# A decoder layer with self attention, cross attention and a mixture of experts: attention operands loaded quad by quad, setup in another order, and the next batch's products between the two chunks of cross queries

## The chip, the cores and the metric

The kernel runs on one core of one Trainium2 chip. The metric is the device time of one execution in microseconds; less is better. One core has five engines with instruction queues of their own: TensorE (PE in the profile; its weight loads are PEld), VectorE (DVE), ScalarE (ACT), GpSimd (POOL) and SyncE (SP, which only issues transfers here). DMA transfers are issued by SP (queue q1) and by POOL (queue q0).

## What is computed

```python
x = x + attn_block(layernorm(x))            # pre-LN self attention (16 heads of 16, causal, T=1024) and a GELU MLP 256-1024-256
x = x + cross_attention(ctx, layernorm(x))  # 154 context keys per batch, masked; Wq, Wk, Wv, Wo
x = x + moe(layernorm(x))                   # 8 experts, top 2, 256-512-256, layernorm per expert, weighted sum
```

x is 4 x 1024 x 256 in float32. All four batches go through the first two lines one after the other; the third line runs once, over the 4096 tokens of all batches.

## The kernel before

**Stages.** A setup block loads and splits the weights and makes the queries, keys and values of batch 0. Then follow four passes of `batch(b, more)`, three of them from a hardware loop (`more` true) and the last one written out (`more` false), and then `moe`: a preparing block, a loop over 72 blocks of 128 rows, and a final transfer that adds two partial sums. Barriers stand between setup, batches and the two parts of `moe`.

**One batch.** Self attention works on 4 quads of 4 heads in two chunks of 512 queries; an order written out by hand (`SELF`) interleaves row maxima (`max`), score tiles (`st`) and the turning of results. Then come the output projection, the MLP in two chunks, the layernorm y3 and the cross queries in two chunks. When `more` is set, the products of the next batch follow here: layernorms y0 and y1 of the next x, values `v`, and eight query and key products (`QK`). Then come cross attention (order `CROSS`, 40 score tiles), the output projection, the layernorm y4, the gate, and the routing of tokens to slots.

**Pieces.** Each query or key product is split into three bf16 pieces: ACT copies it out of PSUM (`piece_one`, L524), DVE subtracts (`left_by_one`, L531), ACT casts the rest (`piece_two`), POOL makes the last (`piece_three`, L539). The buffer `piece` holds two products; ACT may overwrite it only once the transfer of the earlier contents to DRAM has landed. From DRAM the pieces are loaded again, stacked as 96 rows, into `qs` (queries) and `ks` (keys). PE writes these products, the maxima and most transposes into three PSUM banks in turn (`claim`), so a bank that is not drained holds up PE.

**Loads of `qs` and `ks`.** In setup SP loads the stacks of all 16 heads (`stack`, L556 to L569) and only then does the barrier open. In the loop POOL issues 60 loads for the next batch during cross attention (`load_of_next`, L584 and L588), each behind a count of finished score tiles. The cross queries' own 24 loads are issued by SP (L933), and the rows of maxima (`maximum_rows`, L907) go through SP too.

**Residual.** After self attention, x of this batch (`xr`) is loaded again; POOL adds it and the bias `bml` to `res` (L978, L979) while DVE splits the MLP's hidden values (`hidden_low`, L1212).

**Experts.** The float32 weights of the 16 expert matrices are split into a high and a low part. In the last batch POOL makes 6 low parts (L1034), and in the preparing block of `moe` DVE makes the other 10 (L1690).

Of the kernel before, what the change touches and what calls it, by code (L numbers as in the profile page):

```python
# [20 lines left out]
ALU = mybir.AluOpType  # L21
# [10 lines left out]
P = 128  # L32
# [145 lines left out]
N_SUM, N_XSUM = SUM_OF[-1] + 1, XSUM_OF[-1] + 1  # L178
ROWS = [e[1] for e in SELF if e[0] == "row"]
# [17 lines left out]
QKV_STAGES = [(("v", 0), TPC // 2), ("qk", KC * NCH), (("v", 1), TPC // 2), ("qk2", KC * NCH)]  # L197


# [3 lines left out]

FIRST_QKV = first_uses(chunks("y1T", KC) + QKV_STAGES)


def stages(more):

    return ([("attn", banks(SELF))] + chunks("oT", KC) + chunks("proj", TPC // 2) + [("ctx", 2 * KC)]
            + chunks("y2T", KC) + chunks("mlp", TPC // 2)  # L210
            + [(("y3T", 0), KC), (("xq", 0), KC), (("y3T", 1), KC), (("xq", 1), KC)]
            + (chunks("y1T", KC) + QKV_STAGES if more else [])
# [6 lines left out]
EARLY_LOW = 6  # L219

NORMS_QKV = {"y0": 0, "y1": 1}
# [9 lines left out]
def turns(more):  # L231

    return ["oT", "y2T", "y3T"] + ["y1T"] * more + ["xoT", "y4T"]
# [7 lines left out]
def build(nc, ctx, x, ctx_t, mask, wqk, wv, bqk, bv, wp, bp, wfc, bfc, wml, bml, xwq, xwk, xwv, xwo,  # L241
# [23 lines left out]
    def parts(name, shape, at=(None, None)):  # L265
# [28 lines left out]

    tok = place("tok", [P, NT, C], F32)
# [18 lines left out]
    xr, hid, rest2, piece2, ctx_s = overlay(r_at, ("xr", [P, NT, C], F32), ("hid", [P, 3, CH], F32), ("rest2", [P, KC, S2], F32),  # L314
                                            ("piece2", [P, 3, KC, S2], BF16), ("ctx_s", [P, KC, S2W], F32))
    v = place("v", [P, NT, VW], F32)
    un = place("un", [P, 2, CH], F32, at=act_at)
# [20 lines left out]
    raws = overlay(  # L338
        qs_at, *[("raw_" + name, [P, *w[0].shape[1:]], F32) for name, w, _ in split_list])
# [3 lines left out]
    POOL_SPLITS = ("wfc", "wml")  # L343
    raw = {name: r for (name, _, _), r in zip(split_list, raws)}
    mask_u8 = place("mask_u8", [P, NT, S2], U8, at=r_at)
    mask_f = place("mask_f", [P, NT, S2], F32, at=r_at + 2048)
# [12 lines left out]
    xk_dram = nc.dram_tensor("xk_pieces", [P, 3, KC, S2], BF16).ap()  # L359
    y0_dram = nc.dram_tensor("next_residual", [P, NT, C], F32).ap()  # L360

    slots_out, next_in = sem("slots_out"), sem("next_in")
    next_out, xq_out = [sem(f"next_out{n}") for n in range(2 * KC * NCH)], [sem(f"xq_out{n}") for n in range(NCH * KC)]
# [16 lines left out]
    qk_out = [sem(f"qk_out{n}") for n in range(2 * KC)]  # L380
# [9 lines left out]
    res_ready, xa_ready = sem("res_ready"), sem("xa_ready")  # L390
# [77 lines left out]
    def high_parts(act, u0, dst, c):  # L468
        for k in range(KC):
            act.wait_ge(d_full, u0 + k + 1)  # L470
            nc.scalar.copy(dst[0][:, k, cut(c)], psd[:, (u0 + k) % ND, :]).then_inc(hi_done, 1)  # L471
# [1494 lines left out]
```

## Time and profile before

| | us |
|---|---|
| median of 3 runs | 2085.3 |
| lowest and highest | 2080.62 and 2088.29 |
| the profiled execution | 2083.36 |
| its span, first to last instruction | 2081.6 |
| PE busy, share of the span | 1597.3 (77%) |
| DVE busy | 1205.7 (58%) |
| mean granted TensorE clock | 0.882 |

The span is 1.8 us shorter than the same execution's time. Busy time is a sum over stages with different limits: the profile has to be read stage by stage. A batch of the loop takes about 401 us: 155 of self attention, 131 up to cross attention, 84 of cross attention, 31 to its end.

### The profile page before, as it was taken

The page shows a single profiled execution, that of the slowest core. Times are in us where ns is not written, and L with a number is a line of the kernel's source. Part 1 is how long each engine was busy: PE and PEld are TensorE (multiplying, and loading weights), DVE is VectorE, ACT ScalarE, POOL GpSimd, SP SyncE. Part 2 cuts the span into 40 slices and gives each one's busy share as a digit, 9 for nine tenths or more (in the row PEclk, how much of TensorE's full clock was granted, in tenths as well). Part 3 has the DMA queues.
Part 4 walks back from the last instruction along what each step waited for, and adds up shares of the span by engine and source line. Part 5 has one row for each costly group of instructions (what it writes and reads, how often), then busy time and mean ns, then how long its engine had stood idle before and what let it go on. Part 6 is the DMA issues. An engine that isn't in the chain of part 4 may idle for free. (4 is left out here: it accounts for less than half of the span.)

```text
span 2081.6 us, 32781 instructions
## 1 busy us (share of the span) xinstructions
PE 1597.3 (77%) x10699; PEld 1020.5 (49%) x10700; DVE 1205.7 (58%) x2875; ACT 804.3 (39%) x1600; POOL 680.9 (33%) x819
## 2 busy tenths in 40 slices
PE   3169878686998776869977778799875924999992
PEld 2024357534343664344446643443573424888882
DVE  7167565444883754367737443776543473877783
ACT  3026642232465333415644233166432542333331
POOL 6000043433000453410005434000321063877774
PEclk9669999888899998969999889699997957999996
DMA  3920010753000135520010544100305241434346
GB/s 135 149 25 2 2 47 16 166 85 104 1 2 4 52 53 137 89 83 2 2 42 15 98 119 90 55 2 2 105 15 122 92 121 31 65 64 65 62 66 111
DMA packets 99409, 129.89 MB, mean 62 GB/s; under 512 B 37252, under 2 KB 80412, under 8 KB 97332
## 3 DMA queue, kind: packets, MB, share of 16 engines
q1 hardware_dynamic: 69844, 69.45, 15.2%
q0 software_dynamic: 29424, 58.64, 14.2%
q8 instruction: 80, 1.31, 0.3%
q14 instruction: 61, 0.50, 0.1%
HBM read 85.77 MB, written 49.93 MB: 65 GB/s over the span
## 5 line engine op out<-in xcount | busy, mean ns | idle before, releaser
L1053 ACT ACTIVATE probs<-psa 128x512 f32<-128x512 f32 (+3 forms) x928 | 427.8, 516 | 471.1 <-PE psa L1383 282.2
L1180 DVE TENSOR_REDUCE negp<-psd 128x1 f32<-128x512 f32 (+3 forms) x768 | 384.7, 552 | 177.7 <-PE psd L1374 145.7
L1372 PE MATMUL psd<-ks,qs 96*128 96x512 bf16 (+3 forms) x768 | 268.3, 364 | 82.7 <-PEq L401 60.7
L1380 PE MATMUL psa<-qs,ks 98*128 98x512 bf16 (+3 forms) x768 | 251.9, 343 | 20.3 <-DMA qs<-mrow 14.0
L1321 PE MATMUL psv<-probs,v 128*32 128x512 f32 (+4 forms) x2048 | 235.7, 535 | 0.0
L879 POOL CAST mpiece<-negp 128x16 bf16<-128x16 f32 (+1 forms) x48 | 9.7, 202 | 644.4 <-DVE negp L1165 340.6
L1372 PEld LDWEIGHTS psd<-ks,qs 96*128 96x128 bf16 x768 | 77.2, 101 | 255.5 <-DVE negp L1180 135.7
L1185 DVE TENSOR_REDUCE negp<-psd 128x2 f32<-128x308 f32 x256 | 112.8, 474 | 121.4 <-PE psd L1472 119.1
L1380 PEld LDWEIGHTS psa<-qs,ks 98*128 98x128 bf16 x768 | 75.8, 100 | 91.8 <-ACT probs L1053 35.4
L1374 PE MATMUL psd<-hide_q,identb 128*128 128x128 bf16 x512 | 120.7, 239 | 0.0
L471 ACT CAST actT_hi<-psd 128x512 fp32r<-128x512 f32 x96 | 52.9, 588 | 156.9 <-PE psd L465 156.7
L1470 PE MATMUL psd<-xhide_q,identb 128*128 128x308 bf16 x256 | 86.8, 344 | 33.4 <-DMA qs<-xq_pieces 18.2
L1383 PE MATMUL psa<-hide_k,identb 128*128 128x128 bf16 x512 | 110.6, 223 | 0.0
L1143 DVE RECIPROCAL inverse<-psd 128x16 f32<-128x16 f32 x64 | 16.3, 255 | 158.5 <-PE psd L1330 158.5
L493 PE MATMUL psd<-wml_hi,hidT_lo 128*128 128x256 f32 x256 | 78.7, 307 | 37.0 <-DVE hidT_lo L1212 37.0
L1212 DVE TENSOR_TENSOR hidT_lo<-hid,hidT_hi 128x512 fp32r<-128x512 f32 x64 | 81.8, 1297 | 34.5 <-ACT hidT_hi L1084 34.5
L440 POOL TENSOR_SCALAR rstd<-mv 128x4 f32<-128x4 f32 (+1 forms) x32 | 8.4, 264 | 280.7 <-DVE mv L427 280.7
L588 POOL DMA_DIRECT2D qs<-qk_pieces x144 | 73.2, 514 | 63.4 <-PE psa L1479 43.2
L539 POOL TENSOR_TENSOR piece<-rest,piece 128x512 bf16<-128x512 f32 (+1 forms) x56 | 65.1, 1167 | 86.2 <-ACT piece L535 85.7
L418 POOL DMA_INDIRECT moe_slots<-entry,slot x80 | 84.3, 1054 | 23.6 <-issue 23.6
L1586 POOL DMA_INDIRECT y<-moe_tokens,table x77 | 76.5, 993 | 35.3 <-issue 25.1
L1472 PE MATMUL psd<-ks,qs 96*128 96x154 bf16 x512 | 85.7, 256 | 0.0
(280 smaller groups left out, 3969.2 us busy)
## 6 DMA issues: line engine op xcount, KB each, us to landing
qs<-xq_pieces SPq DMA_DIRECT2D x96, 128.0 KB, 6.7
qk_pieces<-piece POOLq DMA_DIRECT2D x24, 384.0 KB, 3.6
ks<-qk_pieces POOLq DMA_DIRECT2D x36, 256.0 KB, 4.8
qs<-qk_pieces POOLq DMA_DIRECT2D x144, 64.0 KB, 2.8
w_raw<-w SPq DMA_DIRECT2D x16, 512.0 KB, 4.5
xq_pieces<-piece POOLq DMA_DIRECT2D x16, 384.0 KB, 6.0
moe_second_sum<-moe_tokens SPq DMA_DIRECT2D x33, 128.0 KB, 2.6
y<-x SPq DMA_DIRECT2D x4, 1024.0 KB, 7.9
```

The lines of the kernel that those rows point to most:

```text
L418: nc.gpsimd.indirect_dma_start(out=slots_dram, out_offset=bass.IndirectOffsetOnAxis(ap=slot[:, j, t:t + 1], axis=0), in_=entry[:, t, j, :] ...
L1053: nc.scalar.activation(probs[:, n % PR, off:], psa[:, n % NA, off:], ACT.Exp, scale=D ** -0.5).then_inc(exp_done, 1)
L1180: nc.vector.tensor_reduce(negp[:, slot_, a // CH, at:at + 1], psd[:, u % ND, 0:b - a], AX.X, ALU.max, negate=True).then_inc(d_free, 1)
L1185: nc.vector.tensor_reduce(negp[:, slot_, 0, at + i0:at + i1], psd[:, u % ND, 0:(i1 - i0) * S2].rearrange("p (i s) -> p i s", s=S2), AX.X, ...
L1212: nc.vector.tensor_tensor(hidT[1][:, f, :], hid[:, n % 3, :], hidT[0][:, f, :].bitcast(F32), ALU.subtract).then_inc(hidT_ready, 1)
L1321: last = nc.tensor.matmul(psv[r * QW:(r + 1) * QW, outs % NV, off:], values[rows, (unit[0] * Q4 + r) * VH:(unit[0] * Q4 + r) * VH + QW], p ...
L1372: last = nc.tensor.matmul(bank[:, 0:bnd - a], qs[0:KS, i // TPC, h, i % TPC * P:(i % TPC + 1) * P], ks[0:KS, h, a:bnd], start=True, stop=n ...
L1374: last = nc.tensor.matmul(bank[:, bnd - a - P:bnd - a], identb[:], hide_q[:], start=False, stop=True)
L1380: last = nc.tensor.matmul(bank[:, off:], ks[0:KSM, h, j * P:(j + 1) * P], qs[0:KSM, c, h, off:], start=True, stop=not diag)
L1383: last = nc.tensor.matmul(bank[:, off:off + P], identb[:], hide_k[:], start=False, stop=True)
L1470: nc.tensor.matmul(bank[:, 0:(i1 - i0) * S2], identb[:], xhide_q[:, i0:i1, :].rearrange("p i s -> p (i s)"), start=True, stop=False)
L1472: last = nc.tensor.matmul(bank[:, (i - i0) * S2:(i - i0 + 1) * S2], qs[0:KS, i // TPC, h, i % TPC * P:(i % TPC + 1) * P], ks2[0:KS, h, 0:S ...
```

## The change

What is done differently, part by part:

1. **Setup.** Two layernorms come before POOL's split of `wfc`, which moves behind the first four pieces; the split of `wml` goes from POOL to DVE; the mask is prepared in DVE's waits; the query and key products come ahead of the values, and `QK` is ordered by half, chunk, then query or key. Only the loads of quad 0 stand ahead of the barrier.
2. **Quads.** SP issues the 18 loads of quads 1, 2 and 3 during self attention, right behind the row of maxima of the quad before. PE waits for `quad_in` at the first maximum of each. In cross attention POOL issues only the 18 loads of the next batch's quad 0, one for every second score tile.
3. **Residual.** `xr` is loaded during self attention; POOL adds `bml` there and writes the sum to DRAM; after the projection an accumulating transfer adds it to `res`.
4. **Middle.** The second half of the MLP's down projection is cut in two around the transposes of y3. Values and the first two products of the next batch stand between the cross queries of chunk 0 and chunk 1, with y1's transposes.
5. **Experts.** All 16 low parts are made by DVE: 8 in the preparing block once POOL has issued its scatters, 8 in the block of the loop, where the first fetches and gathers now stand too.

```diff
+QUAD_LOADS = (1 + NCH) * NTERM
...
-    QK = [(n, c) for n in range(2 * KC) for c in range(NCH)]
+    QK = [(2 * half + which, c) for half in range(KC) for c in range(NCH) for which in range(2)]
...
+    def quad_loads(g):
+
+        n, h = g * Q4 // HH * 2, g * Q4 % HH
+        heads, rows = slice(g * Q4, (g + 1) * Q4), slice(h * D, (h + Q4) * D)
+        loads = [(ks[t * D:(t + 1) * D, heads, :], qk_dram[n + 1, rows, KPIECE[t], :]) for t in range(NTERM)]
+        loads += [(qs[t * D:(t + 1) * D, c, heads, :], qk_dram[n, rows, QPIECE[t], cut(c)]) for t in range(NTERM) for c in range(NCH)]
+        return [(dst, src.rearrange("(h d) t -> d h t", d=D)) for dst, src in loads]
...
-            pieces_out(sp, 0)
-            pieces_out(sp, 1)
-
+            for m in range(EARLY_QK):
+                pieces_out(sp, m)
+            sp.wait_ge(lo_dve, 2)
+            sp.wait_ge(res_ready, NCH)
+            for n in range(2):
+                sp.wait_ge(qk_out[n], NCH * 16)
+            for dst, src in quad_loads(0):
+                sp.dma_start(dst, src).then_inc(stack_in, 16)
+            for m in range(EARLY_QK, len(QK)):
+                pieces_out(sp, m)
             sp.wait_ge(cleared, 3 * 16)
...
                 for g, row in enumerate(ROWS):
                     maximum_rows(g, row)
+                    if row in UNITS[0:2 * (GROUPS - 1):NCH]:
+                        for dst, src in quad_loads(row[0] + 1):
+                            sp.dma_start(dst, src).then_inc(quad_in, 16)
+                    if row == UNITS[-3]:
+                        load_x(sp, xr, b, xr_in)
...
+                def tokens_and_bias(n):
+
+                    if n == ADD_AFTER:
+                        pool.wait_ge(xr_in, 16)
+                        nc.gpsimd.tensor_tensor(xr[:], xr[:], bml_s[:].unsqueeze(1).to_broadcast([P, NT, C]), ALU.add).then_inc(xb_ready, 1)
+                        pool.wait_ge(xb_ready, 1)
+                        pool.dma_start(xb_dram, xr[:]).then_inc(xb_out, 16)
...
+                    pool.dma_start(res[:, part, :], xb_dram[:, part, :], accum_op=ALU.add, max_dma_last_dim=4096).then_inc(xa_in, 16)
                 scatter(range(NT // 2))
 
-                pool.wait_ge(ln_done, NORMS["y2", NCH - 1] + 1)
-                pool.wait_ge(xr_in, 16)
-                pool_once(pool, nc.gpsimd.tensor_tensor(res[:], res[:], xr[:], ALU.add))
-                nc.gpsimd.tensor_tensor(res[:], res[:], bml_s[:].unsqueeze(1).to_broadcast([P, NT, C]), ALU.add).then_inc(xa_ready, 1)
...
+                query_pieces(0)
                 if more:
                     pool.wait_ge(ln_done, NORMS["y1"] + 1)
                     for c in range(NCH):
                         bias_of_next_residual(c)
-                    qkv_pool(pool, 0, len(QK), send=True)
+                    qkv_pool(pool, 0, 1, send=True)
+                query_pieces(1)
+                if more:
+                    qkv_pool(pool, 1, len(QK), send=True)
...
+                loads = {2 * n: load for n, load in enumerate(quad_loads(0), 1)}
...
                 def max_self(bank, unit, r, i, a, bnd):
                     h = unit[0] * Q4 + r
+                    if unit[0] > 0 and unit == UNITS[NCH * unit[0]] and r == 0 and i == unit[1] * TPC and a == 0:
+                        pe.wait_ge(quad_in, unit[0] * QUAD_LOADS * 16)
...
+                down_pair(FIRST["mlp", 1, 0], 0)
+                pe.wait_ge(ln_done, NORMS["y3", 0] + 1)
+                turn(pe, FIRST["y3T", 0], tok, 0)
+                down_pair(FIRST["mlp", 1, 1], 1)
+                queries(0)
+                if more:
+                    pe.wait_ge(ln_done, NORMS["y1"] + 1)
+                    turn(pe, FIRST["y1T", 0], y1, 0)
+                    turned(pe, FIRST["y1T", 0])
                     values_tensor(pe, FIRST, 0)
-                    qk_tensor(pe, FIRST, 0, EARLY_QK)
+                pe.wait_ge(ln_done, NORMS["y3", 1] + 1)
+                turn(pe, FIRST["y3T", 1], tok, 1)
+                if more:
+                    qk_tensor(pe, FIRST, 0, 1)
+                queries(1)
+                if more:
+                    turn(pe, FIRST["y1T", 1], y1, 1)
+                    qk_tensor(pe, FIRST, 1, 2)
+                    turned(pe, FIRST["y1T", 1])
                     values_tensor(pe, FIRST, 1)
-                    qk_tensor(pe, FIRST, EARLY_QK, len(QK))
+                    qk_tensor(pe, FIRST, 2, len(QK))
...
+            dve.wait_ge(slots_sent, 1)
+            for n in LOWS_FIRST:
+                low_of_expert(dve, n)
...
+            for n in range(E, len(EXPERT_LOADS)):
+                low_of_expert(dve, n)
             x_low(0, 0)
...
+            pe.wait_ge(expert_low, len(EXPERT_LOADS))
             up(0, 0, expert[0])
```

## Rows read from the trace of the kernel before

**Rows 1.** Stretch, length; busy PE, PEld, DVE, ACT, POOL; clock, DMA share, GB/s.

```profile
62.00:117.00 55.00, 0.02 (x1) 0.05 (x2) 0.00 (x1) 0.00 (x0) 0.54 (x1) 0.52 1.02 132
117.00:272.00 155.00, 142.84 (x1062) 61.03 (x1063) 102.34 (x218) 87.05 (x200) 3.45 (x17) 0.92 0.01 3
337.00:403.00 66.00, 45.58 (x255) 39.16 (x254) 27.93 (x66) 17.57 (x32) 29.12 (x30) 0.89 0.56 118
403.00:487.00 84.00, 69.50 (x454) 31.56 (x454) 34.16 (x84) 29.30 (x50) 34.50 (x70) 0.88 0.47 86
```

**Rows 2.** Timeline of setup: start, duration, engine (SPq is SP's queue), line, operation.

```profile
55.09 7.38 SPq L569 DMA_DIRECT2D qs<-qk_pieces  x12
...
116.98 0.27 PE L1372 MATMUL psd<-ks,qs 96*128 96x128 bf16 x1 [57.07 <-PEq L401]
```

**Rows 3.** Timeline, DVE: layernorm scalings of 8 tiles, two of setup, one of a batch.

```profile
12.59 6.87 DVE L433 TENSOR_SCALAR y<-y,mv,rstd 128x256 f32<-128x256 f32 x8 [1.92 <-POOL rstd L442]
...
25.02 9.65 DVE L433 TENSOR_SCALAR y<-y,mv,rstd 128x256 f32<-128x256 f32 x8 [0.82 <-POOL rstd L442]
...
316.83 2.68 DVE L433 TENSOR_SCALAR y<-y,mv,rstd 128x256 f32<-128x256 f32 x8 [2.21 <-POOL rstd L442]
```

**Rows 4.** Timeline of batch 0's self attention: the first row's transfer, and maximum 48.

```profile
126.47 1.25 SPq L907 DMA_DIRECT2D qs<-mrow  x2
...
143.44 0.17 DVE L1165 TENSOR_TENSOR negp<-negp 128x16 f32<-128x16 f32 x1
```

**Rows 5.** Timeline: DVE beside POOL's additions, DVE alone, and the final accumulating transfers.

```profile
36.56 0.69 DVE L477 TENSOR_TENSOR actT_lo<-psd,actT_hi 128x512 fp32r<-128x512 f32 x1 [0.16 <-ACT actT_hi L471]
...
34.81 6.16 POOL L607 TENSOR_TENSOR res<-y,bp 128x1024 f32<-128x1024 f32 x2 [0.40 <-POOL four_ident L763]
...
297.13 11.98 DVE L1212 TENSOR_TENSOR hidT_lo<-hid,hidT_hi 128x512 fp32r<-128x512 f32 x5 [0.71 <-ACT hidT_hi L1084]
...
301.31 4.88 POOL L979 TENSOR_TENSOR res<-res,bml 128x2048 f32<-128x2048 f32 x1
...
328.96 0.69 DVE L1212 TENSOR_TENSOR hidT_lo<-hid,hidT_hi 128x512 fp32r<-128x512 f32 x1 [0.71 <-ACT hidT_hi L1084]
...
2055.75 6.55 POOL L1770 DMA_DIRECT2D out<-moe_second_sum  x8 [2.58 <-DMA moe_second_sum<-y_out,table]
```

**Rows 6.** Timeline of the middle of batch 0: last hidden value, pieces, first cross maximum.

```profile
335.93 0.69 DVE L1212 TENSOR_TENSOR hidT_lo<-hid,hidT_hi 128x512 fp32r<-128x512 f32 x1 [0.70 <-ACT hidT_hi L1084]
...
370.18 0.72 POOL L994 DMA_DIRECT2D xq_pieces<-piece  x1 [0.30 <-POOL piece L539]
...
370.83 4.84 POOL L602 TENSOR_TENSOR y<-y,bp 128x1024 f32<-128x1024 f32 x2
...
380.88 1.27 ACT L524 ACTIVATE piece<-psd,bqk 128x512 bf16<-128x512 f32 x2 [11.06 <-DMA xq_pieces<-piece]
...
394.64 0.69 ACT L524 ACTIVATE piece<-psd,bqk 128x512 bf16<-128x512 f32 x1 [8.01 <-DMA qk_pieces<-piece]
...
402.78 7.69 DVE L1185 TENSOR_REDUCE negp<-psd 128x2 f32<-128x308 f32 x16
```

**Rows 7.** PE's waits in cross attention, batch 0, then last batch: total us, times, longest.

```profile
PE psa L1477 <- DMA qs<-mrow: 10.7, 4, 4.5
...
PE psd L1470 <- DMA qs<-xq_pieces: 18.2, 1, 18.2
PE psa L1477 <- DMA qs<-mrow: 2.3, 1, 2.3
```

**Rows 8.** DMA issues of batch 0's cross attention: count, KB each, median us to landing.

```profile
qs<-qk_pieces POOLq DMA_DIRECT2D x46, 64.0 KB, 2.7
```

**Rows 9.** Timeline, DVE: end of the last batch, the preparing block, the first expert block.

```profile
1673.14 9.47 DVE L433 TENSOR_SCALAR tok<-res,mv,rstd 128x256 f32<-128x256 f32 x4 [0.28 <-POOL rstd L442]
...
1707.36 11.43 DVE L1690 TENSOR_TENSOR w_lo<-w_raw,w_hi 128x1024 fp32r<-128x1024 f32 x10
...
1742.51 0.85 DVE L1810 TENSOR_TENSOR xT_lo<-psd,xT_hi 128x256 fp32r<-128x256 f32 x2 [23.71 <-ACT xT_hi L1783]
```

More of the change, by code:

```diff
@@ L178 @@
 N_SUM, N_XSUM = SUM_OF[-1] + 1, XSUM_OF[-1] + 1
+ADD_AFTER = sum(e[0] == "st" for e in SELF[:SELF.index(("pieces", UNITS[-2]))]) + 1
 ROWS = [e[1] for e in SELF if e[0] == "row"]
@@ L231, in turns @@
 def turns(more):
-    return ["oT", "y2T", "y3T"] + ["y1T"] * more + ["xoT", "y4T"]
+    late = ["y3T", "y1T"] if more else ["y3T"]
+    return [(name, c) for name in ("oT", "y2T") for c in range(NCH)] + [(name, c) for c in range(NCH) for name in late] + [
+        (name, c) for name in ("xoT", "y4T") for c in range(NCH)]
 def decoder(nc, **tensors):
@@ L466, in turn, with high_parts @@
             last.then_inc(d_full, 1)
-    def high_parts(act, u0, dst, c):
-        for k in range(KC):
+    def high_parts(act, u0, dst, c, ks_=range(KC)):
+        for k in ks_:
             act.wait_ge(d_full, u0 + k + 1)
@@ L633, in qkv_scalar @@
                 n, c = QK[m - 1]
-                piece_two(act, qk_use(first, m - 1), piece[:, n % 2, 1, cut(c)], rest[:, n % 2, cut(c)], qk_p2)
+                piece_two(act, first["qk", m - 1], piece[:, n % 2, 1, cut(c)], rest[:, n % 2, cut(c)], qk_p2)
     def qkv_vector(dve, first, start, stop):
@@ L638, in qkv_vector @@
             n, c = QK[m]
-            u = qk_use(first, m)
+            u = first["qk", m]
             if n >= 2:
@@ L1086, in _, with query_first @@
                 act.wait_ge(xk_out, 16)
-                for c in range(NCH):
-                    high_parts(act, FIRST["y3T", c], actT, c)
+                def query_first(c):
                     for k in range(KC):
@@ L1114, in _ @@
                     high_parts(act, FIRST["xoT", c], actT, c)
-                if not more:
-                    expert_highs(range(0, E // 2))
                 for c in range(NCH):
@@ L1430, in _ @@
                     if c:
-                        down(c - 1)
+                        pe.wait_ge(hidT_ready, FC)
+                        for n in range(TPC // 2):
+                            down_pair(FIRST["mlp", 0] + n, n)
                     turned(pe, FIRST["y2T", c])
@@ L1439, in _, with queries @@
                         last.then_inc(fc_full, 1)
-                down(NCH - 1)
-                for c in range(NCH):
-                    pe.wait_ge(ln_done, NORMS["y3", c] + 1)
-                    turn(pe, FIRST["y3T", c], tok, c)
+                def queries(c):
                     turned(pe, FIRST["y3T", c])
@@ L1613, in _ @@
             sp.wait_ge(tab_in0, 32)
-            sp.wait_ge(slots_filled, 1)
-            for n in range(AHEAD):
-                fetch(sp, 0, n)
         @block.gpsimd
@@ L1735, in step @@
                 fetch(sp, i, s + AHEAD)
+            for n in range(AHEAD):
+                fetch(sp, 0, n)
             loop(sp, step)
@@ L1760, in step @@
                 gather(pool, i, s + GATHER_AHEAD)
+            for n in range(GATHER_AHEAD):
+                gather(pool, 0, n)
             loop(pool, step)
```

315 lines of the change are left out of this document (148 added, 167 removed).

## Prediction, made before the changed kernel ran

> **What bounds the kernel now.** I read the table of stages first. Between 62 and 117 us no engine works and the DMA engines are full at 132 GB/s, while during self attention they stand at a share of 0.01 and PE is busy 143 of 155 us [rows 1]: the kernel waits for transfers in one place and leaves them idle in the next. Then I read the timelines at the joints. In setup the loads begin at 55.1 and PE starts at 117.0 after an idle time of 57.1 us [rows 2]. In the MLP of each batch DVE runs slow beside POOL [rows 5]. From the last hidden value (336.6) to the first cross maximum (402.8) pass 66.2 us, in which PE is busy 45.6 and ACT waits 11.1 and 8.0 us for writes of pieces to land [rows 1, 6]. In cross attention PE waits for rows of maxima, 10.7 us in a loop batch and 2.3 in the last, which has no loads for a next batch [rows 7]. The expert loop is not touched. So I sum stage by stage against the profiled execution's 2083.4 us, which lies 1.9 below the median of the runs. The three runs span 7.7 us, so about 0.5% (10 us) is what can be told from no change.
>
> **Setup.** One quad is 18 loads: 6 of 128 KB and 12 of 64 KB, 1.57 MB. All four were 6.3 MB; three of them, 4.72 MB, leave the stretch at 132 GB/s: 35.7 us. The layernorm scalings ran 6.87 and 9.65 us beside POOL's splits; without POOL they take 2.68 [rows 3]: 11.2 us, of which I take 9, since mask work now stands in DVE's waits. The layernorm is then ready at about 25.7 instead of 34.7. From there to the first load 20.4 us passed [rows 2, 3]; with products ahead of values and each piece sent at once I take 17.5, 3 us less. The four later pieces (1.57 MB) go out behind quad 0's loads, as they did behind loads before. Sum 48, I take 49 with the barrier's PE start near 68. From below, 36 us (the transfers alone); from above 57, all of PE's idle time.
>
> **Self attention.** Quad 1's loads follow the first row at 126.5 + 1.25 us and move 1.57 MB at 132 GB/s in 12 us, plus landing: about 143. They are needed when maximum 48 is through, 143.4 [rows 4]. So this wait is worth 0 to 4 us a batch; quads 2 and 3 follow rows with as much work or more behind them, and the second row is due only after the queue is free again. I take +1 for each of four batches: +4, at worst +16. The x load and the write of the sum are 1 MB each on idle queues.
>
> **MLP.** Five splits took 11.98 us; alone they follow ACT's pace of 0.69 + 0.71 = 1.40 each, 7.0 in all [rows 5]. With POOL's additions gone, 5 us come off each of four batches, and everything to the last hidden value shifts with it, as DVE's next work follows directly. POOL's one remaining addition (4.88) stands beside maxima read from PSUM. For that the nearest row is a DVE subtraction from PSUM at 0.69 us inside a POOL addition of 6.16, as fast as without one [rows 5]: I cost it at nothing. The Trainium skill agrees in its GPSIMD Engine Reference, Key points: POOL shares its SBUF interfaces with VectorE, and contention comes with two SBUF inputs or a two-port mode. The accumulating transfers are 2 of 512 KB; eight such end the span, issued from 2055.8 [rows 5], in at most 26 us. Two are issued before the slow splits, 297.1, and first used behind the scaling that ends at 319.5, 314.5 after the shift [rows 3, 5]: hidden.
>
> **The middle of a loop batch.** PE's 45.6 us are the floor, so at most 20 can go [rows 1]. Before, the first product waits until all four query pieces are written; the last was issued at 370.2 (33.6 us after the last hidden value) and released ACT at 380.9 (44.3), 10.7 us later among 24 loads [rows 6]. From there to the first cross maximum took 21.9. After, the pieces of chunk 0 are out early and two products are drained before that point. Chunk 1's query pieces move back by the work put ahead of them: 38 matmuls at 45.6/255 us are 6.8 us, of which I let 4 run in waits that PE has anyway (20 of 66 us): issue at about 36.5. Half of the loads are then through, so the write lands in 5 rather than 10.7: 41.5. The rest needs two products less (some 3 us) and most of the 8.0 us wait less, as products 0 and 1 were written long before; I take 5 of it: 14 remain. First maximum at 56 instead of 66.2: 10 us. Bounds: 0, when the writes of products 2 and 3 land late behind loads and the 1 MB residual write, and 20, PE's floor. With the 5 of the MLP: 15 for each of three batches, 45. POOL's bias addition of 4.84 us [rows 6] may now meet a layernorm scaling, which costs up to 3.5 us; it lies inside the bounds.
>
> **The last batch** has no products to hide behind. Its 18.2 us wait for query loads [rows 7] shrinks by what chunk 0's loads start earlier, as its transposes and their splits now run beside the second half of the down projection: 8 transposes at 0.18 us and two splits of 0.69 with ACT's ahead of them [rows 1, 5], an estimated 4. With the MLP's 5: 9 (bounds 5 and 14).
>
> **Cross attention.** 18 of 60 loads stay. The wait for rows falls from 10.7 toward 2.3; three tenths of the difference stay, so 6 us for each of three batches: 18 (9 to 25).
>
> **The end.** Four scalings took 9.47 us beside POOL's splits and 2.68/2 without [rows 3, 9]: 8. In the preparing block ten splits took 11.43, among POOL's scatters; now eight wait for the scatters and eight stand ahead of the first expert block, which began at 1742.5 [rows 9]. The scatters speed up by about 4, the splits after them cost it back in part: 2 gained, between 5 gained and 4 lost.
>
> **Sum.** 49 + 45 + 9 + 18 + 8 + 2 - 4 = 127. 2083.4 - 127 = 1956; I predict 1955.
>
> **Rivals.** *A: the middle stays bound by transfers.* The same megabytes still go through; the DMA engines move 118 GB/s over the 66 us [rows 1]. Against it: they do nothing in the first third of it. Only the MLP's gain is left: 30 us less, 1985. *B: the products hide to PE's floor*, 20 instead of 10 a batch, and setup gives 55: 36 us more, 1919. Against it: three PSUM banks and two piece buffers, and ACT's waits [rows 6]. *C, slower: quads arrive late.* If SP's loads ran one after another at the 2.7 us from issue to landing of a 64 KB load [rows 8], 18 would take 49 us, 31 more than the cover; twelve waits in four batches cost 370 us, and the time is 2320. It decides against the change from some 11 us per wait. The Trainium skill's DMA: Bandwidth & Descriptors (Anatomy of one DMA) gives each transfer about 2.0 us fixed besides its bytes, which speaks for smaller loads costing more; by that formula 18 in a row would be an estimated 40 us. The trace speaks against a row: 36 loads took at most 62 us, 1.7 each, at full DMA rate [rows 1, 2]. *D: no net change.* Quads late by about 10 us each, or setup held by another chain so that half the sum is eaten: 2075 to 2092.
>
> **How the numbers follow.** Forecast 0.67, A 0.15, B 0.12, C 0.03, D 0.03. The forecast's own range is 1930 to 1975; A and B with the bounds of setup widen it to 1912 to 1993. Faster by over 0.5%: 0.67 + 0.15 + 0.12 and a little of D, 0.95; within: 0.02; slower: 0.03.
>
> **What would show it.** PE's first matmul near 68 us, the DMA idle before it gone; a DMA share of about 0.25 in self attention, and PE's wait for the quads below 2 us at the first maximum of quad 1; hidden splits at 0.69 us throughout; 51 to 61 us from last hidden value to first cross maximum; waits for rows near 4 us. Wrong would be a PE start after 80, waits of over 4 us at a quad, or a cross stage that begins as late as before because ACT still waits for pieces.

## The result, and the profile after

| | before | after |
|---|---|---|
| median, us | 2086.78 (4 runs) | 1958.84 (4 runs) |
| lowest and highest | 2080.62 and 2088.29 | 1955.9 and 1964.69 |
| profiled span | 2081.6 | 1956.1 |
| mean granted clock | 0.882 | 0.891 |

The ratio is 0.9396, 95% interval 0.9366 to 0.9425: 6.0% faster, 128 us between the medians and 125.5 us between the two profiled spans. The forecast was 1955. To see whether it came about as forecast, I cut both traces at the same six points (first self maximum, first and last hidden split, first and last cross maximum of each batch, last instruction; starts and ends from VectorE's timeline) and compared stage by stage:

| stage | forecast gain | measured gain | before, then after |
|---|---|---|---|
| setup, to the first self maximum | 49 | 53.8 | 117.4; 63.6 |
| self attention to the first hidden split, 4 batches | -4 | -0.1 | 705.6; 705.7 |
| hidden stretch of the MLP, 4 batches | 20 | 27.7 | 42.3, 43.4, 43.4, 44.4; 36.1, 36.1, 37.5, 36.1 |
| middle of the loop batches | 30 | 10.0 | 66.2, 66.9, 67.2; 63.3, 64.2, 62.8 |
| middle of the last batch | 4 | -2.7 | 46.1; 48.7 |
| cross attention, 4 batches | 18 | 30.0 | 63.9, 61.7, 61.6, 50.6; 52.9, 52.5, 51.9, 50.4 |
| from there to the next batch | 0 | -0.3 | 159.7; 160.0 |
| last cross maximum to the end | 10 | 7.1 | 441.5; 434.4 |
| sum | 127 | 125.5 | |

The sum agrees because the misses cancel: the two middles gave 27 us less than forecast, the others 25 more. The middle is the step that failed.

First the stretches of the trace after (columns as in [rows 1]): setup from the first load of a quad, self attention of batch 0, its middle cut where transfers begin, its cross attention.

```profile
43.00:63.00 20.00, 6.18 (x38) 4.44 (x36) 12.94 (x13) 4.90 (x8) 6.73 (x5) 0.71 0.83 161
63.59:239.48 175.89, 159.50 (x1175) 74.25 (x1174) 116.95 (x260) 94.14 (x213) 13.38 (x25) 0.92 0.30 50
276.00:298.00 22.00, 19.67 (x136) 18.49 (x136) 15.73 (x45) 4.26 (x8) 7.92 (x11) 0.90 0.05 18
298.00:338.00 40.00, 24.60 (x117) 19.74 (x117) 17.71 (x20) 12.83 (x23) 19.11 (x18) 0.84 0.95 185
338.87:391.76 52.89, 48.83 (x342) 25.10 (x342) 31.50 (x76) 19.07 (x31) 13.11 (x25) 0.88 0.15 48
```

Against [rows 1], the 55 us in which no engine worked are gone: from the first load to PE's start pass 20 us, and VectorE works for 12.9 of them. In the middle the transfers still fill the DMA engines (0.95) for 40 us, with PE busy for only 24.6 of them; in the 22 us ahead of that they are idle (0.05): the first piece of the stage is written at 295.6. In cross attention their share fell from 0.47 to 0.15.

Setup's timeline after (SPq is SP's queue), the counterpart of [rows 2, 3]:

```profile
14.84 2.67 DVE L446 TENSOR_SCALAR y<-y,mv,rstd 128x256 f32<-128x256 f32 x8 [0.43 <-POOL rstd L455]
24.33 2.67 DVE L446 TENSOR_SCALAR y<-y,mv,rstd 128x256 f32<-128x256 f32 x8 [0.96 <-POOL rstd L455]
43.08 2.68 SPq L693 DMA_DIRECT2D ks<-qk_pieces  x6
45.80 7.11 SPq L693 DMA_DIRECT2D qs<-qk_pieces  x12
63.59 2.54 DVE L1185 TENSOR_REDUCE negp<-psd 128x1 f32<-128x128 f32 x8 [6.39 <-PE psd L1388]
```

Both scalings take 2.67 us (6.87 and 9.65 before); the first load starts at 43.1 instead of 55.1, and the first maximum follows at 63.6.

Self attention of batch 0: the first row, the loads of quad 1 behind it, and PE's longest wait for a transfer in this stretch (us in total, times, longest), against [rows 4].

```profile
72.67 1.25 SPq L893 DMA_DIRECT2D qs<-mrow  x2
73.97 2.92 SPq L900 DMA_DIRECT2D ks<-qk_pieces  x6
76.94 6.38 SPq L900 DMA_DIRECT2D qs<-qk_pieces  x12
```

```profile
PE psa L1394 <- DMA qs<-mrow: 2.7, 1, 2.7
```

No row of PE's waits names a quad's load: the cover held.

The middle of batch 0 in order of time, against [rows 5, 6]:

```profile
274.84 0.69 DVE L1217 TENSOR_TENSOR hidT_lo<-hid,hidT_hi 128x512 fp32r<-128x512 f32 x1 [0.71 <-ACT hidT_hi L1076]
295.97 7.91 DVE L446 TENSOR_SCALAR tok<-res,mv,rstd 128x256 f32<-128x256 f32 x4
298.61 4.78 POOL L594 TENSOR_TENSOR y<-y,bp 128x1024 f32<-128x1024 f32 x2
298.63 24.49 SPq L923 DMA_DIRECT2D qs<-xq_pieces  x24
316.31 0.71 POOL L996 DMA_DIRECT2D xq_pieces<-piece  x1 [0.30 <-POOL piece L554]
320.26 1.27 ACT L539 ACTIVATE piece<-psd,bqk 128x512 bf16<-128x512 f32 x2 [4.02 <-DMA xq_pieces<-piece]
323.16 0.43 SPq L927 DMA_DIRECT2D next_residual<-y  x1
324.01 0.71 POOL L607 DMA_DIRECT2D qk_pieces<-piece  x1 [0.30 <-POOL piece L554]
336.32 0.69 ACT L539 ACTIVATE piece<-psd,bqk 128x512 bf16<-128x512 f32 x1 [9.72 <-DMA qk_pieces<-piece]
338.87 7.65 DVE L1190 TENSOR_REDUCE negp<-psd 128x2 f32<-128x308 f32 x16
```

The last query piece is issued at 316.3, 40.8 us after the last hidden value (forecast 36.5), and lands in 4.0 (forecast 5). ACT then waits 9.72 us for a product's write that was issued at 324.0, behind twelve query loads and the residual's 1 MB. The scaling of y3's second chunk, 1.4 us without POOL, took 7.9 beside POOL's bias addition.

PE's waits for rows in batch 0's cross attention are 2.8 us, against 10.7 in [rows 7]:

```profile
PE psa L1500 <- DMA qs<-mrow: 2.8, 1, 2.8
```

At the end, against [rows 9]:

```profile
1554.69 1.38 DVE L446 TENSOR_SCALAR tok<-res,mv,rstd 128x256 f32<-128x256 f32 x4 [0.28 <-POOL rstd L455]
...
1580.96 9.16 DVE L1605 TENSOR_TENSOR w_lo<-w_raw,w_hi 128x1024 fp32r<-128x1024 f32 x8
1583.32 1.96 POOL L431 DMA_INDIRECT moe_slots<-entry,slot  x1 [0.30 <-issue]
1595.18 0.96 POOL L431 DMA_INDIRECT moe_slots<-entry,slot  x1 [0.30 <-issue]
```

The scaling of 9.47 us is 1.38. The splits did not wait for the scatters: they start at 1581.0, the last scatter at 1595.2.

### The profile page after: what moved, and what is told of

It reads as the page before. It is cut to its first block and busy times, and to the rows that moved or that the text cites. A ratio compares the mean times of both kernels' runs of the same rounds, so it can differ in the third digit from the quotient of the medians.

```text
span 1956.1 us, 32903 instructions
## 1 busy us (share of the span) xinstructions
PE 1588.5 (81%) x10699; PEld 1015.6 (52%) x10700; DVE 1185.7 (61%) x2882; ACT 805.8 (41%) x1600; POOL 589.9 (30%) x694
## 5 line engine op out<-in xcount | busy, mean ns | idle before, releaser
L1386 PE MATMUL psd<-ks,qs 96*128 96x512 bf16 (+3 forms) x768 | 268.2, 363 | 38.4 <-PEq L414 16.9
L1394 PEld LDWEIGHTS psa<-qs,ks 98*128 98x128 bf16 x768 | 76.1, 100 | 91.4 <-ACT probs L1044 36.4
L484 ACT CAST actT_hi<-psd 128x512 fp32r<-128x512 f32 x96 | 53.9, 589 | 152.1 <-PE psd L478 152.0
L506 PE MATMUL psd<-wml_hi,hidT_lo 128*128 128x256 f32 x256 | 76.4, 298 | 15.8 <-DVE hidT_lo L1217 15.8
L478 PE MATMUL psd<-ident,tok 128*128 128x128 f32 x320 | 54.2, 328 | 42.0 <-DVE tok L446 31.6
L1821 ACT CAST hT_hi<-psa 128x512 fp32r<-128x512 f32 x72 | 42.3, 587 | 103.4 <-PE psa L1923 103.4
```

Source lines behind the costliest of these rows:

```text
L1386: last = nc.tensor.matmul(bank[:, 0:bnd - a], qs[0:KS, i // TPC, h, i % TPC * P:(i % TPC + 1) * P], ks[0:KS, h, a:bnd], start=True, stop=n ...
L1394: last = nc.tensor.matmul(bank[:, off:], ks[0:KSM, h, j * P:(j + 1) * P], qs[0:KSM, c, h, off:], start=True, stop=not diag)
```

## The experiments

Two theories for the middle. **T**: the transfers set it; what matters is how many there are ahead of the last product's write, and how early they can begin. **K**: the clash of VectorE's scaling with POOL's bias addition makes chunk 1's queries late. Every experiment is an edit of the changed kernel (1958.8 us); its ratio is to the kernel before, on the same chip. That kernel's median was 2086.8 us beside the changed one, 2088.7 beside E1 to E4, 2081.7 beside E5 to E8, 2081.8 beside E9 to E11 and 2090.0 beside E12, so totals of different groups can be told apart to some 8 us only. A middle or a cross attention that no edit touched repeated within some 2 us, so the stages say more than the totals; the last stage, from the last cross maximum to the end, ran from 430.1 to 437.6 us in experiments that don't touch it.

**E1, the scaling first.**

```diff
                 query_rests(0)
+                norm_scale(dve, NORMS["y3", 1], res, tok, 1)
                 if more:
                     low_parts(dve, FIRST["y1T", 0], group("y1T", 0), actT, 0)
-                norm_scale(dve, NORMS["y3", 1], res, tok, 1)
```

> The changed kernel, but VectorE scales the second chunk of y3 directly after the rests of the first chunk's cross queries, ahead of the low parts of y1's first chunk, so that the scaling is over before POOL's bias addition starts. In the changed kernel's trace it took 7.6 to 7.9 us beside that addition, where four scalings alone take 1.4, and from the last hidden value to the first cross maximum passed 62.8 to 64.2 us in a loop batch (predicted: 56). Theory K (the clash of the scaling with POOL's addition is what failed in the prediction): the queries of chunk 1 come 6 us earlier, the middle shrinks to about 57 us in each of three batches, and the kernel is some 18 us faster than the changed one (1941 against 1959). Theory T (transfers set the middle: ScalarE waits 9.7 to 10.6 us until the third product's first buffer is written, behind twelve query loads and the residual write of 1 MB): the scaling is fast but ScalarE's wait grows by as much; 0 to 6 us faster than the changed kernel in all.

1951.9 us, ratio 0.9337 (0.9305 to 0.9369). Middles 62.0, 58.5, 62.9. The scaling fell to 3.87 us, not to 1.4, since POOL's subtraction for the first piece now runs beside it:

```profile
293.13 3.87 DVE L446 TENSOR_SCALAR tok<-res,mv,rstd 128x256 f32<-128x256 f32 x4 [0.19 <-POOL rstd L458]
...
333.88 0.69 ACT L539 ACTIVATE piece<-psd,bqk 128x512 bf16<-128x512 f32 x1 [9.44 <-DMA qk_pieces<-piece]
```

ACT's wait stays at 9.44 us, and in batch 0 the last query piece goes out 39.8 us after the last hidden value, 1.0 earlier. 2.3 us a batch, most of it in one batch, is near what T allowed and far from K's 6. The clash itself was shortened, not removed, so this run alone doesn't exclude K.

**E2, the residual's write late.**

```diff
-                if more:
-                    sp.wait_ge(res_ready, NCH)
-                    sp.dma_start(y0_dram, y0[:]).then_inc(y0_out, 16)
...
                     maximum_rows(len(ROWS) + g, row)
+                    if more and g == 0:
+                        sp.wait_ge(res_ready, NCH)
+                        sp.dma_start(y0_dram, y0[:]).then_inc(y0_out, 16)
```

> The changed kernel, but SP issues the 1 MB write of the next residual behind the first row of maxima of cross attention, and no longer ahead of the writes of products 2 to 7. Theory T: ScalarE's wait of 9.7 to 10.6 us for the write of a product falls to 3 to 7 us, the middle of a loop batch to 56 to 60 us from 63, and the kernel is 9 to 21 us faster than the changed one, less what cross attention gives back (POOL now waits for the write ahead of the loads of quad 0: 0 to 3 us a batch). Theory K: the wait is for the twelve query loads, which came late with chunk 1, and the write costs nothing: within 5 us of the changed kernel.

1942.9 us, ratio 0.9294 (0.9276 to 0.9311). Middles 60.9, 61.5, 61.1: 2.2 us a batch, short of the 56 to 60 that T had; ACT's wait fell to 6.7, as T had it. The write is a part of what holds the middle, a small one; cross attention gave nothing back (52.0, 51.7, 51.8). The total fell by more than this stage explains.

**E3, both.** 

> Both edits: the scaling ahead of y1's low parts, and the residual's write behind the first row of cross attention. If K and T each name a part of the loss, the gains add: middle at 53 to 56 us and 21 to 30 us faster than the changed kernel (1929 to 1938). If T alone holds, as fast as with the late write alone; if K alone holds, as fast as with the early scaling alone.

1937.1 us, ratio 0.9286 (0.9253 to 0.9319). Middles 59.7, 60.4, 60.0: 3.4 us a batch, 1.2 more than the late write alone. The total meets the expectation and the middle doesn't (53 to 56 expected). Some 9 us of the total came from the stretch between the batches, 51.7, 51.3 and 48.2 us against 54.3, 54.4 and 51.3, at a mean granted clock of 0.82 to 0.86 against 0.79 to 0.80 (last section).

**E4, the old order of the middle.** Cross queries of both chunks first, then y1's transposes, values and products; everything else as changed.

```diff
-    own += [(("y1T", 0), KC), (("v", 0), TPC // 2), (("y3T", 1), KC)] + products(0, 1) + [(("xq", 1), KC), (("y1T", 1), KC)] + products(1, 2)
-    return own + [(("v", 1), TPC // 2)] + products(2, 2 * KC * NCH)
+    own += [(("y3T", 1), KC), (("xq", 1), KC), (("y1T", 0), KC), (("y1T", 1), KC), (("v", 0), TPC // 2)] + products(0, 2 * NCH)
+    return own + [(("v", 1), TPC // 2)] + products(2 * NCH, 2 * KC * NCH)
...
                 queries(0)
+                pe.wait_ge(ln_done, NORMS["y3", 1] + 1)
+                turn(pe, FIRST["y3T", 1], tok, 1)
+                queries(1)
```

> The changed kernel with the order of the middle undone: cross queries of both chunks, their pieces and writes first, then transposes of y1, values and products as in the kernel before; the half down projections stay interleaved with the transposes of y3, and setup, loads, MLP and end stay as changed. If the order alone is worth the 3 us a batch by which the middle shrank (66.2 to 67.2 before, 62.8 to 64.2 after), the kernel is some 10 us slower than the changed one. If the order is worth the 10 us a batch that the prediction gave it and another thing in the new middle costs 7, it is 30 slower. If the order is worth nothing, or the clash of the scaling with POOL's addition (which this order does not have) eats it, within 5 us.

1948.2 us, ratio 0.9327 (0.9311 to 0.9343): faster than the changed kernel, which no expectation had. Middles 59.9, 60.3, 60.4, so 3.2 us a batch less than with the new order. Its middle, batch 0:

```profile
295.64 0.83 POOL L996 DMA_DIRECT2D xq_pieces<-piece  x1 [0.30 <-POOL piece L554]
311.95 0.71 POOL L996 DMA_DIRECT2D xq_pieces<-piece  x1 [0.30 <-POOL piece L554]
316.11 1.48 ACT L539 ACTIVATE piece<-psd,bqk 128x512 bf16<-128x512 f32 x2 [4.51 <-DMA xq_pieces<-piece]
328.23 0.69 ACT L539 ACTIVATE piece<-psd,bqk 128x512 bf16<-128x512 f32 x1 [7.34 <-DMA qk_pieces<-piece]
```

The last query piece goes out 36.4 us after the last hidden value instead of 40.8. The 6.5 us between this middle and that of the kernel before come with the other edits. A likely one, not tried by itself, is the cut down projection: the first piece goes out 20.1 us after the last hidden value, against 24.4 before (batch 1: 763.81 against 739.42). The old order also has no clash, since the scaling then comes ahead of POOL's bias addition; by E1 the clash is 1.0 of the 4.4 us by which the last piece is earlier. So the products between the two chunks, the change's own idea, cost 3 us a batch here, the clash that they bring included.

**E9, six query loads late.** If T holds, taking loads away from the middle must shorten it by their DMA time. The last six of the 24 are needed only by quad 2.

```diff
-                for c in range(NCH):
-                    for k in range(KC):
+                def load_queries(c, k):
...
+                for c, k in XQ[:-1]:
+                    load_queries(c, k)
...
                     maximum_rows(len(ROWS) + g, row)
+                    if g == 0:
+                        load_queries(*XQ[-1])
```

> The changed kernel, but the last six of the 24 query loads of a batch (chunk 1, heads 8 to 15, first needed by quad 2 of cross attention) are issued behind the first row of maxima, no longer ahead of the first maximum. Theory T (transfers set the middle; 24 loads of 128 KB keep the DMA engines full, 12 of them for 12.4 us, so about 1 us each): the middle of a loop batch falls from 63 to 64 us to 57 to 58 and that of the last batch from 48.7 to 42 to 43; some 24 us faster than the changed kernel, less what the late loads take from rows of maxima. Theory K (the clash of VectorE's scaling with POOL's addition sets it, which stays): within 5 us in the loop batches, so at most 6 faster in all, from the last batch.

1933.4 us, ratio 0.9279 (0.9252 to 0.9307). Middles 56.7, 56.9, 56.9: 6.6 us a batch, six loads at 1.1 us, with the clash left in place, where K allowed 5 us over the three loop batches. So the transfers set the middle, as T says. K is a small part at most: shortening the clash gave 1.2 us a batch from E2 to E3, and 2.3 in E1. Batch 0 of this kernel, its stretches, its queue and ACT's last wait for a product's write:

```profile
277.00:300.00 23.00, 20.67 (x140) 19.48 (x141) 16.72 (x47) 4.25 (x8) 8.92 (x12) 0.90 0.05 18
300.00:333.00 33.00, 24.20 (x116) 19.27 (x115) 17.12 (x20) 13.09 (x23) 18.73 (x18) 0.91 0.95 199
```

```profile
300.00 21.20 SPq L922 DMA_DIRECT2D qs<-xq_pieces  x18
...
331.05 0.69 ACT L539 ACTIVATE piece<-psd,bqk 128x512 bf16<-128x512 f32 x1 [3.02 <-DMA qk_pieces<-piece]
...
342.86 2.41 SPq L893 DMA_DIRECT2D qs<-mrow  x4
345.31 2.94 SPq L922 DMA_DIRECT2D qs<-xq_pieces  x6
```

The share is still 0.95, for 33 us instead of 40, and ACT waits 3.02 us instead of 9.72: the stage follows the transfers. The last batch was forecast to gain 6 and took 46.7 us. That is no gain that can be told: E1 to E3, which leave this batch as it was, took 46.6, 47.5 and 46.9. PE still waits 16.2 us there for query loads (16.4 in the changed kernel), so the six loads were not what it waited for.

**E10 and E11, old against new order without those transfers.** E10 has E1, E2 and E9 together in the new order; E11 has E2 and E9 in the old one, where the scaling comes first anyway.

> The late six loads, the late write of the residual and the early scaling together, in the changed kernel's order of products. Theory T: the gains of the three add as long as the DMA engines stay full: about 9 us off each loop batch's middle (63 to 54) and 6 off the last; 30 to 40 us faster than the changed kernel (1919 to 1929). If PE's own 45.6 us and ScalarE's chain bind before that, 57 to 58 in the middle and 22 to 30 us faster.

> The late six loads and the late write of the residual in the old order of the middle (both chunks' cross queries ahead of all products), all else as in the changed kernel. With all transfers in place the old order was 3 us a batch faster than the new one (60.3 against 63.3), because chunk 1's query pieces are written 4 us earlier. If transfers still set the pace, it stays faster than the new order with the same edits, at a middle of 51 to 53 us (1915 to 1925). If the new order hides the products once the transfers no longer bind, it is now slower than that one by 2 to 5 us a batch.

E10: 1932.2 us, ratio 0.9268 (0.9243 to 0.9292), middles 54.6, 54.6, 52.9 (E1 is one part of them). E11: 1938.9 us, ratio 0.9307 (0.9282 to 0.9331), middles 57.5, 56.2, 55.6. With fewer transfers in the way the sign turns: the new order's middle is 2.4 us a batch shorter than the old one's. With all transfers and the scaling first in both (E1 against E4) it was 0.9 longer, and without E1's edit 3 longer. These differences are not much larger than what a stage repeats by. ACT's waits for product writes go with it: none is over 2.0 us in E10 (batch 0 below), the longest in E11 is 3.3:

```profile
323.88 0.69 ACT L539 ACTIVATE piece<-psd,bqk 128x512 bf16<-128x512 f32 x1 [0.96 <-DMA qk_pieces<-piece]
326.50 0.69 ACT L539 ACTIVATE piece<-psd,bqk 128x512 bf16<-128x512 f32 x1 [1.43 <-DMA qk_pieces<-piece]
329.46 0.69 ACT L539 ACTIVATE piece<-psd,bqk 128x512 bf16<-128x512 f32 x1 [1.77 <-DMA qk_pieces<-piece]
```

The intervals of the totals overlap, and E10 is no faster than E9: its total gained 27 us where 30 to 40 were expected, because its cross attention is 2.3 to 4.1 us a batch longer than the changed kernel's. Neither late transfer costs that alone: the residual's write left cross attention at 51.7 to 52.0 us (E2), the six loads at 52.8 to 53.3 (E9), and only both together took it to 55.2, 56.6 and 56.0 (E10) and, in the old order, 54.1, 56.3 and 55.8 (E11). How they add up there stays open. E9 and E10 beat both kernels, and so do E2, E3, E4 and E11.

**E5, all quads in setup.**

```diff
+            for g in range(1, GROUPS):
...
+                for dst, src in quad_loads(g):
+                    sp.dma_start(dst, src).then_inc(stack_in, 16)
```

> The changed kernel, but setup loads the quads 1 to 3 as well (54 loads more, 4.72 MB, as soon as the weight splits under them are done), which batch 0 then loads again during its self attention as before. Theory of the prediction (the term of the transfers: 4.72 MB at 132 GB/s, 35.7 us): first self maximum at about 99 us instead of 63.6, the kernel 36 us slower than the changed one (1995). Rival, by the changed trace (quad 0's 18 loads and what follows them took 19.8 us from the first load to PE's start, against 61.9 for four quads, so 42 us for three): 42 us slower. Second rival (the setup gain is of the new order of products and layernorms, the loads would hide): under 15 us slower.

1988.3 us, ratio 0.9541 (0.9512 to 0.957). First self maximum at 96.08, 32.5 us later: the term of the transfers, forecast at 35.7. These loads are half the size of those that the kernel before had (keys of 128 KB instead of 256, queries of 64 instead of 128). Two stretches of loads alone, the kernel before and then E5:

```profile
89.00:112.00 23.00, 0.00 (x0) 0.00 (x0) 0.00 (x0) 0.00 (x0) 0.00 (x0) 0.50 1.11 119
61.00:91.00 30.00, 0.00 (x0) 0.00 (x0) 0.00 (x0) 0.00 (x0) 0.00 (x0) 0.50 1.12 146
```

At 146 GB/s the 4.72 MB take 32.3 us, which is what E5 gave back; at the 119 of the kernel before they take 39.7. What in the loads makes the rate differ wasn't tried.

**E6, POOL's splits back ahead.**

```diff
+            low_of_weight(pool, nc.gpsimd, POOL_SPLITS[0], lo_pool)
             inverse_deviation(pool, NORMS_QKV["y1"], 1e-10)
+            low_of_weight(pool, nc.gpsimd, POOL_SPLITS[1], lo_pool)
```

> The changed kernel, but POOL takes the splits of wfc and wml again, one behind each of setup's two inverse deviations, beside VectorE's layernorm scalings. Theory of the prediction (the scalings slow down beside POOL): they take about 6.9 and 9.7 us instead of 2.67 each, everything behind them in setup moves back by 9 us or a little more, and the kernel is 8 to 11 us slower than the changed one. Rival (the wait in setup is for other things, and the scalings' time is hidden): under 3 us slower.

1964.3 us, ratio 0.9423 (0.9397 to 0.945). First self maximum at 72.58, 9.0 us later; the total is 5.5 us above the changed kernel's median, the profiled span 6.9.

```profile
14.86 6.87 DVE L446 TENSOR_SCALAR y<-y,mv,rstd 128x256 f32<-128x256 f32 x8 [0.44 <-POOL rstd L455]
28.54 6.84 DVE L446 TENSOR_SCALAR y<-y,mv,rstd 128x256 f32<-128x256 f32 x8 [0.96 <-POOL rstd L455]
```

The clash is the forecast's 9. The changed kernel's first load starts 12.0 us earlier than the one before (43.08 against 55.09), so 3 us ahead of it are left for the new order, as forecast.

**E7, POOL's additions back in the MLP.**

```diff
+                pool.dma_start(xr2[:], xb_dram).then_inc(xa_in, 16)
                 scatter(range(NT // 2))
...
+                pool_once(pool, nc.gpsimd.tensor_tensor(res[:], res[:], xr2[:], ALU.add))
+                nc.gpsimd.tensor_tensor(res[:], res[:], bml_s[:].unsqueeze(1).to_broadcast([P, NT, C]), ALU.add).then_inc(xb_ready, 1)
```

> The changed kernel, but the tokens come back by a plain transfer, and POOL adds them and the bias to the sum in the MLP, in two additions as in the kernel before; no accumulating transfer. Theory of the prediction, with the size that the changed kernel showed (the hidden stretch of a batch fell from 42.3 to 44.4 us to 36.1): the splits of the hidden values run slow beside the additions again, 5 to 8 us in each of four batches, 20 to 30 us slower than the changed kernel. Rival (the MLP's gain is of other edits, such as the memory layout): within 5 us of the changed kernel.

1983.3 us, ratio 0.9513 (0.9483 to 0.9544). Hidden stretches 43.2, 44.5, 43.2, 43.3: 7.1 us a batch back, 28.5 in all. Two rows show where:

```profile
245.58 12.61 DVE L1218 TENSOR_TENSOR hidT_lo<-hid,hidT_hi 128x512 fp32r<-128x512 f32 x5 [0.71 <-ACT hidT_hi L1077]
274.12 0.69 DVE L1218 TENSOR_TENSOR hidT_lo<-hid,hidT_hi 128x512 fp32r<-128x512 f32 x1 [0.23 <-ACT hidT_hi L1077]
```

The Trainium skill's rule that the forecast cited (GPSIMD Engine Reference, Key points) is borne out by E7: subtractions with two SBUF inputs slow down beside POOL's additions, five from 7.0 us to 12.61. The scalings of E6 slow down too, from 2.67 to 6.87; no row shows whether they run in the two-port mode that the rule names.

**E8 and E12, loads back in cross attention.** E8 adds 18 loads of keys to the 18 that stay; E12 puts the whole old list of 60 back.

```diff
+                keys_again = [load for g in range(1, GROUPS) for load in quad_loads(g)[:NTERM]]
+                loads.update({2 * n + 1: load for n, load in enumerate(keys_again, 1)})
```

```diff
+                keys = [("k", n, t) for n in (1, 3) for t in range(NTERM)]
+                loads = {n: keys[n // 2 - 1:n // 2] for n in range(2, 2 * len(keys) + 1, 2)}
+                for g in range(GROUPS - 1):
...
+                        loads.setdefault((g + 1) * per_quad + n + 1, []).extend(queries[n * len(queries) // per_quad:(n + 1) * len(queries) // per_quad])
```

> The changed kernel with 18 loads more in the cross attention of each loop batch (keys of quads 1 to 3, 128 KB each, issued by POOL between the 18 that stay), which self attention then loads again. Theory of the prediction (loads in cross attention make the rows of maxima late): PE's waits for rows rise from about 2.8 us a batch to 5 to 8, and cross attention from 52 to 53 us to 55 to 58; 8 to 15 us slower in all. Rival (cross attention gained from something else than the 42 loads that left it): PE's waits and the time stay within 3 us.

> The changed kernel with all 60 loads of the four quads back in the cross attention of each loop batch, in the list of the kernel before (keys of 256 KB, two steps apart, then queries of 64 KB, up to three a step, the last quad's behind the last score); self attention loads quads 1 to 3 once more. If those loads are the whole of what cross attention gained (63.9, 61.7, 61.6 us before, 52.9, 52.5, 51.9 after), it is back at 61 to 64 us and the kernel 30 us slower than the changed one (1989), with PE's waits for rows back from 2.8 to 10 us a batch. If a load costs what the 18 extra ones did (cross attention 1.5 us longer), it comes to 56 us and the kernel is 10 to 12 us slower (1970).

E8: 1957.1 us, ratio 0.939 (0.936 to 0.9421), no change in the total. Cross attention took 54.0, 53.9 and 53.9 us, 1.5 a batch more, but the last batch's, which has no such loads, took 2.1 more too. What rose for certain are PE's waits for rows, to 4.0 to 4.2 us a batch from 2.8 where 5 to 8 were expected, too little for the totals to show. E12: 1987.7 us, ratio 0.95 (0.9477 to 0.9522); cross attention 63.3, 61.8, 61.7, the kernel before to within 0.6 us. PE's waits for rows over the whole run, E8 and then E12 (10.6 in the changed kernel), and in batch 0 of E12:

```profile
PE psa L1502 <- DMA qs<-mrow: 18.5, 11, 3.1
```

```profile
PE psa L1527 <- DMA qs<-mrow: 33.5, 10, 5.1
...
PE psa L1527 <- DMA qs<-mrow: 10.7, 3, 5.1
```

The old list is the whole of the 10 us a batch: 7.9 are PE's waits, and PE's granted clock is back at 0.85 to 0.86. 18 loads more cost 1.5 a batch at most, these 42 cost 10; whether it is their number, their sizes or their steps that makes the difference wasn't tried.

## Why the prediction came out, and where it failed

**Setup** was forecast at 49 and gave 53.8. Up to the first load 12.0 us came off, the forecast's 9 for the clash (9.0 in E6) and 3 for the order. From there to the first maximum 62.3 us became 20.5, which is 41.8, where the forecast had 35.7 for the transfers. The mechanism stands, the rate was mis-sized: 132 GB/s is the mean of a stretch that also holds the writes of two products' pieces [rows 1], and the loads alone moved at 119, which makes 39.7 us of them. What the last 2 us are stays open.

**Self attention**: a loss of 4 forecast, none found. PE waited for no quad, so rivals C and the late half of D had nothing to stand on. The fixed 2.0 us that rival C quotes from the Trainium skill's DMA: Bandwidth & Descriptors (Anatomy of one DMA) are fitted there to transfers that POOL issues. These loads are SP's, and eighteen were issued within 9.4 us.

**MLP**: right mechanism, shown by E7; the term was mis-sized, 5 against 6.9 a batch. I had read the slow splits off batch 0 alone (11.98 us for five, [rows 5]), the mildest of the four: the first eight splits took 15.8, 16.9, 16.9 and 16.7 us, and 11.0 after. That makes 5.6; the other 1.3 lie between the two halves of the stretch, and E7 brought them back too.

**The middle of the loop batches** is where the prediction failed: 10 a batch forecast, 3.3 measured, at 62.8 to 64.2 where 51 to 61 was given. The step was "half of the loads are then through, so the write lands in 5", and after it "most of the 8.0 us wait less". The query write did land in 4.0 us. But it was issued 4.3 us later than forecast, and the next wait did not shrink from 8.0 to 3, it grew to 9.7, because ACT's next free buffer hung on a product's write behind the same transfers. The clash of scaling and bias addition, for which the forecast allowed 3.5 us, cost the scaling 6.5; shortening it gave 1.2 to 2.3 us of the middle (E1, E3). I had set rival A aside because the DMA engines do nothing in the first third of the middle [rows 1]. The rows after show that nothing of this stage can be transferred in that third (share 0.05, first piece at 295.6), and that from the first piece on the engines are full for 40 us (0.95). So A was right for this stage and only for this one; E9 shows it by taking six loads away, and E4 shows that the new order makes it worse by 3 us, most likely because it delays chunk 1's pieces by 4.4. POOL's write, issued at 324.0, released ACT at 336.3 behind SP's transfers. That agrees with the Trainium skill's DMA: Bandwidth & Descriptors, Issuing engines are not separate DMA queues: transfers of all issuing engines run on the same 16 DMA engines and interleave.

**The last batch's middle** was forecast to gain 4 and lost 2.7. Chunk 0's first piece goes out 2.8 us earlier than before, but chunk 1's last 4.4 later (36.4 against 32.0 us after the last hidden value): y3's second half comes behind transposes now, and its scaling takes 3.9 us beside POOL's pieces instead of 1.4. The term of the forecast that failed is the wait for query loads, 18.2 us, which fell to 16.4 and not by 4. How much was lost is less sure: the same stage took 46.6 to 48.6 us in E1 to E8, which leave it as it is, against 46.1 before.

**Cross attention**: 6 a batch forecast, 10 measured; the mechanism is shown by E12. I had let three tenths of the difference in row waits stay, so 4.8 us; 2.8 stayed, and the waits gave 7.9 in batch 0 instead of 5.9. PE also ran at a granted clock of 0.88 to 0.89 instead of 0.84 to 0.85 and was busy 48 to 49 us instead of 51 to 52. With that the stage left the range that the forecast had for it (25 at most for the three batches, 29.9 measured).

**The end**: the scaling gave its 8. The preparing block, forecast to gain 2, lost 1 by difference, within what this stage varies by without an edit. The gain was to come from scatters that run without splits beside them; the eight splits did not wait for them, and the sixteen scatters took 23.7 us against 24.8 (4 less forecast).

The total came out near the forecast because setup, MLP and cross attention each gave more than I had taken, by about as much as the middles gave less. That is luck of the sum and no support for the middle.

## What to carry to other kernels

Ask for each stage when its first transfer can start and for how long the DMA engines are full from there; idle DMA time ahead of the first piece is no room, and work moved in front of a write only delays a stage that the transfers set. Then look for transfers whose first reader comes later than the stage's end: moving six of 24 loads behind the first row gave 6.6 us a batch, twice what the whole change had gained there, and with them and the residual's write out of the way the reordering turned from a small loss of the stage into a small gain. Take a rate from a stretch that holds nothing but the transfers in question: 132 GB/s was a mean with larger writes in it, the loads moved at 119. Check a forecast stage by stage even when the total is met.

## What the hardware showed that I had not expected

- Twelve query loads of 128 KB, 16 partitions and 1 KB runs each, kept the DMA engines at a share of 0.9 and more for some 12 us while moving 119 to 134 GB/s, and the stretch with the residual's write reached 355 to 403: a full share says little of the bytes. The DMA view of 270 to 340 us, in 40 slices (tenths of busy time, GB/s):

```profile
DMA  0000000000000005499999998358999999999920
GB/s 1 1 1 1 1 0 0 0 0 0 9 0 0 0 0 211 119 207 134 127 128 119 126 128 157 147 194 197 194 127 259 210 131 129 167 355 403 370 91 0
```

- A semaphore that POOL raises behind its scatters was up at 1581.0 us, when VectorE passed its wait, 14 us before the last scatter began on the profile.
- The same untouched stretch between batches took 54.27 us at a granted clock of 0.79 and 50.92 at 0.86 within one execution of E10:

```profile
386.11:440.38 54.27, 36.49 (x243) 23.83 (x246) 22.12 (x90) 15.04 (x28) 6.24 (x13) 0.79 0.22 70
763.06:813.98 50.92, 33.28 (x243) 20.59 (x246) 22.02 (x90) 15.04 (x28) 6.25 (x13) 0.86 0.24 75
```

  PE's matmuls took 36.49 and 33.28 us. The clock stood at 1.00 (2.4 GHz) in both until PE's wait of 4.1 us for a layernorm, during or right behind which it fell; the last 20.4 us of the first then ran at 0.50 (1.2 GHz) throughout, the last 17.0 of the second at a mean of 0.60. Over three batches such differences moved E3's total by 9 us with no edit there, which is why the middle was judged by its own stage.
